# The DRAM scratch of q and k, laid out in the order in which it is read

### What does this kernel compute?

```python
qh = (q @ Wq.T + bq).reshape(N, L, h, d)
kh = (k @ Wk.T + bk).reshape(N, L, h, d)
vh = (v @ Wv.T + bv).reshape(N, L, h, d)
energy = jnp.einsum('nqhd,nkhd->nhqk', qh, kh)
attn = jax.nn.softmax(energy / math.sqrt(d), axis=-1)
out = jnp.einsum('nhql,nlhd->nhqd', attn, vh)
out = out.transpose(0, 2, 1, 3).reshape(N, L, E)
x = x + jnp.tanh(g_xattn[0]) * (out @ Wo.T + bo)   # q from layernorm(x), k and v from the context
...                                                # routed and shared feed-forward
```

### What was edited?

The scratch gets the axes slot, side, high or low half, parity of the head, feature in the head, pair of heads, token. A load then reads, for each of 16 partitions, one contiguous run of 8 KB, where it read eight of 1 KB that lay 32 KB apart. The store of a side becomes four transfers of 128 KB, one for each chunk of `qk_s`; each writes runs of 1 KB that lie 8 KB apart. A side's semaphore counts 64 a batch, not 16.

```diff
-        qk_d = nc.dram_tensor("qk_d", (R, 8, P, L), F32, kind="Internal").ap()
+        qk_d = nc.dram_tensor("qk_d", (R, 2, 2, 2, D, PAIRS, L), F32, kind="Internal").ap()
...
             def half_out(A, side):
                 if A.b > 0:
-                    sp.wait_ge(qk_st[side], A.n(16))
+                    sp.wait_ge(qk_st[side], A.n(64))
                 for done in ((qh_ok, ql_ok), (kh_ok, kl_ok))[side]:
                     sp.wait_ge(done, A.n(1, 1))
-                sp.dma_start(qk_d[A.slot, 4 * side:4 * side + 4].rearrange("c p t -> p c t"),
-                             qk_s[:, 4 * side:4 * side + 4, :].bitcast(F32)).then_inc(qk_st[side], 16)
+                for half in range(2):
+                    for oc in range(EC):
+                        rows = qk_d[A.slot, side, half][:, :, oc * PAIRS // EC:(oc + 1) * PAIRS // EC, :].rearrange("q d s t -> s q d t")
+                        sp.dma_start(rows, qk_s[:, 4 * side + 2 * half + oc, :].bitcast(F32)).then_inc(qk_st[side], 16)
...
-                        c8 = 4 * side + 2 * half
-                        rows = qk_d[F.slot, c8:c8 + 2].rearrange("c p t -> (c p) t")
-                        rows = rows.rearrange("(s q d) t -> q d s t", q=2, d=D)[par]
+                        rows = qk_d[F.slot, side, half, par]
...
-                    sp.wait_ge(qk_st[1], F.n(16, 16))
-                    sp.wait_ge(qk_st[0], F.n(16, 16))
+                    sp.wait_ge(qk_st[1], F.n(64, 64))
+                    sp.wait_ge(qk_st[0], F.n(64, 64))
...
-                        moved(act, qk_st[side], A.n(16))
+                        moved(act, qk_st[side], A.n(64))
```

### What did one profiled run look like?

How to read it: one execution, slowest core, us unless ns; L and a number is a source line. 1 busy time by engine, 2 the same in 40 slices (tenths; PEclk the granted TensorE clock), 3 DMA queues, 4 the chain that set the end, 5 groups by cost and what they waited for, 6 DMA issues and landing times.

```text
span 904.5 us, 19935 instructions
## 1 busy us (share of the span) xinstructions
PE 806.3 (89%) x7166; PEld 719.4 (80%) x7167; DVE 547.9 (61%) x1182; ACT 413.7 (46%) x695; POOL 376.4 (42%) x384
## 2 busy tenths in 40 slices
PE   2478999999999998862799999999999999999993
PEld 2355777777777776552699999999999999999993
DVE  5266788888888888564434434353534334676764
ACT  5227777666766766620233333333333333333340
POOL 4424435666665533436214404050532312454543
PEclk9879999999999999975899999999999999999997
DMA  4979999999999994249613323231423113444443
GB/s 152 219 158 183 173 176 211 203 211 207 202 192 211 183 174 92 79 145 325 210 59 128 95 92 95 90 128 58 128 81 104 59 58 98 147 143 147 145 133 105
DMA packets 114633, 131.08 MB, mean 145 GB/s; under 512 B 10641, under 2 KB 106385, under 8 KB 114577
## 3 DMA queue, kind: packets, MB, share of 16 engines
q1 hardware_dynamic: 102432, 97.30, 47.0%
q0 software_dynamic: 10032, 30.94, 10.5%
q10 hardware_dynamic: 2112, 2.10, 0.8%
HBM read 74.99 MB, written 55.05 MB: 144 GB/s over the span
## 4 chain that ended last, share of the span: by engine, by line
PE 57%; issue 12%; DMA 9%; DVE 9%; POOL 7%; SPq 2%; ACT 2%; POOLq 0%; DVEq 0%; ACTq 0%
PE bank L468 9%; PE bank L470 8%; PE bank L469 8%; PE bank_sm L468 6%; PE bank_sm L470 6%; PE bank_sm L469 6%; DMA ygb<-ys_d,ig 4%; PE bank_ss L495 4%; DVE row_max L1079 4%; PE bank_sm L506 3%; PE bank L522 2%; POOL xs_d L1292 2%; DMA q<-qk_d 2%; PE bank_ss L665 2%; POOL yga L1316 2%
## 5 line engine op out<-in xcount | busy, mean ns | idle before, releaser
L1079 DVE TENSOR_REDUCE row_max<-bank_sm 128x4 f32<-128x1024 f32 x128 | 156.6, 1223 | 63.4 <-PE bank_sm L506 57.4
L468 PE MATMUL bank<-xg_h,w_h 128*128 128x256 f32 x600 | 174.2, 290 | 0.0
L470 PE MATMUL bank<-xg_l,w_h 128*128 128x256 f32 x600 | 170.0, 283 | 0.0
L469 PE MATMUL bank<-xg_h,w_l 128*128 128x256 f32 x600 | 169.8, 283 | 0.0
L967 DVE TENSOR_TENSOR gT_l<-gg,gT_h 128x1024 fp32r<-128x1024 f32 x50 | 85.0, 1699 | 97.0 <-ACT gT_h L863 97.0
L760 ACT ACTIVATE probs_T<-bank_ss 128x1024 f32<-128x1024 f32 x128 | 131.2, 1025 | 25.4 <-PE bank_ss L495 25.3
L967 DVE TENSOR_TENSOR xg_l<-bank_ss,xg_h 128x512 fp32r<-128x512 f32 x50 | 34.6, 692 | 137.0 <-ACT xg_h L851 137.0
L468 PE MATMUL bank_sm<-w_h,gT_h 128*128 128x256 f32 x400 | 113.7, 284 | 2.9 <-DVE gT_l L967 2.9
L469 PEld LDWEIGHTS bank<-xg_h,w_l 128*128 128x128 f32 x600 | 114.6, 191 | 0.0
L468 PEld LDWEIGHTS bank<-xg_h,w_h 128*128 128x128 f32 x600 | 114.6, 191 | 0.0
L470 PEld LDWEIGHTS bank<-xg_l,w_h 128*128 128x128 f32 x600 | 114.2, 190 | 0.0
(11 more groups left out here) (166 smaller groups left out, 1918.8 us busy)
## 6 DMA issues: line engine op xcount, KB each, us to landing
qk_d<-qk_s SPq DMA_DIRECT2D x32, 512.0 KB, 9.4
w_raw<-wall POOLq DMA_DIRECT2D x27, 512.0 KB, 4.1
k<-qk_d SPq DMA_DIRECT2D x96, 128.0 KB, 5.0
q<-qk_d SPq DMA_DIRECT2D x96, 128.0 KB, 7.7
xg<-xs_d SPq DMA_DIRECT2D x34, 256.0 KB, 2.7
ys_d<-y_s SPq DMA_DIRECT2D x34, 256.0 KB, 2.2
x<-x SPq DMA_DIRECT2D x16, 256.0 KB
c_s<-ctxT SPq DMA_DIRECT2D x16, 256.0 KB, 3.5
```

The costliest lines, as they stand in the source:

```text
L468: pe.matmul(out, ah, bh, start=first and k == 0, stop=False)
L469: pe.matmul(out, al, bh, start=False, stop=False)
L470: r = pe.matmul(out, ah, bl, start=False, stop=last and k == n - 1)
L1079: v.tensor_reduce(mx[B.slot][:, :, :].rearrange("p t (r q) -> p r t q", r=2)[:, :, :, p], SM[:, :].rearrange("p (r t k) -> p r t k", r=2, ...
```

### How fast was the old version?

| | before |
|---|---|
| time, median of 3 runs | 907.62 us (906.67 to 909.09) |
| the profiled execution's own time, and its span | 906.31 us, 904.5 us |
| busy: TensorE, VectorE, ScalarE, GpSimd | 89%, 61%, 46%, 42% |
| DMA queue q1 (all of SyncE's transfers) | 102432 packets, 97.30 MB, 47.0% |
| store of a side (`qk_d<-qk_s`), x32, 512 KB | 9.4 us to landing |
| load of k (`k<-qk_d`), x96, 128 KB | 5.0 us to landing |
| load of q (`q<-qk_d`), x96, 128 KB | 7.7 us to landing |

### What did the forecast say?

The prediction took mid-attention to be bound by TensorE and its exchange with VectorE and ScalarE, not by transfers. It summed 907.6 - 4 (net fill gain) + 0.6 to about 904.2 us, range 899.5 to 908.8.

### Faster or slower?

Change in run time: +12.3%.

| | before | after |
|---|---|---|
| time, median | 908.65 us (905.43 to 912.44, 10 runs) | 1025.19 us (1010.26 to 1031.58, 10 runs) |
| ratio, 95% interval | | 1.1225 (1.1173 to 1.1276) |
| profiled execution: its time, span | 906.31 us, 904.5 us | 1015.35 us, 1013.5 us |
| busy: TensorE, VectorE, ScalarE, GpSimd | 89%, 61%, 46%, 42% | 83%, 55%, 41%, 37% |
| load of k, load of q: us to landing | 5.0, 7.7 | 4.7, 7.8 |

What follows compares the result with a forecast made beforehand.

Steps and rivals of the forecast that it cites:

- Attention is bound by TensorE and its partners, not by transfers: Mid-attention: TensorE and its exchange with VectorE and ScalarE bind, TensorE busy 242.20 of 250 us; faster loads gain almost nothing.
- Three more issues a side fall into idle time: Mid-attention: three more store issues a side, 0.43 us each, fall into a queue with idle time.
- The last of four stores is issued 1.3 us later, but is smaller: about 1 us is lost: Fill: the last of four stores is issued 3 x 0.43 = 1.3 us later but is smaller, losing about 1 us.
- The loads go slowly because of 1 KB pieces scattered in DRAM, and 8 KB runs give back 5 us: Fill: with 8 KB runs the last load lands some 5 us after issue instead of 9.90, giving back about 5 us.
- only as a risk: Fill: the 16 destination partitions, which stay, might set the load rate; the chance of this takes some of the gain.
- On the slow side, unchanged loads and later stores cost 3 us, 911 us: Fill grows 1.3 us and a few batches wait for stores, some 3 us in all; slower by over 0.3%: 0.11.

### Why was the prediction wrong?

The main cause of the measured 1025.19 us: **the new stores run on 4 of the 16 DMA engines.** The view in which q and k are now written has four head pairs as its outermost axis. While such stores run alone the DMA share is 0.27 and the rate 96 GB/s, some 24 GB/s an engine. The packets say the same by count: each of the 128 stores carries 4 small packets of 4 bytes besides its data, where a store of the kernel before carries 16. That this axis alone decides was shown on the old layout, in which neither the loads nor the order of the writes changed, but for unused rows that both skip, with the store of a side cut into four transfers throughout:

| outermost axis of a store | stores alone: share, GB/s | small packets a store | period, batches 6 to 15 | time | ratio to before |
|---|---|---|---|---|---|
| 128 | – | 16 | 20.89 us | 911.5 us | 1.0045 |
| 8 | 0.54, 190 | 8 | 22.19 us | 939.65 us | 1.0338 |
| 4 | 0.27, 96 | 4 | 27.72 us | 1024.98 us | 1.1311 |
| 4, new layout (the change) | 0.27, 96 | 4 | 27.25 us | 1025.19 us | 1.1225 |
| 32, new layout | – | 16 | 21.19 us | 918.5 us | 1.0126 |

The runs show this for an outermost axis of 4 or 8 in the view of the scratch, and nothing of it for 32 and 128. How the engines are chosen they don't show, nor what other lengths do.

How this becomes time: the four engines hardly ever rest. Counted over the packet records of the changed kernel between 90 and 340 us, fewer than four packets are in flight in 2.5% of the time, and four to six in 28% (in the kernel before 6% and 3%). For the time that this costs there is an estimate, by rates from the traces: a batch stores 1.05 MB at 96 GB/s (10.9 us), loads 1.57 MB at 131 GB/s (12.0 us), and moves about 1.05 MB of x, the context and the results and 0.52 MB of scattered rows at some 390 GB/s (4.0 us; 385 in the kernel before between 44 and 46 us): 27.0 us, against a measured period of 27.25. The scattered rows came into this sum only after the runs; without them it is 25.6 us. With the loads at the old layout's 126 GB/s the same sum gives 27.4 for the axis of 4 (measured 27.72) and, with 190 GB/s for the stores, 22.0 for the axis of 8 (22.19). With the stores at 372 GB/s, the rate of the kernel before between 44.5 and 46.5 us, where the DMA share was 1.05, it gives 19.3 us, below the 20.95 us of the period before, and so the transfers don't show. The records don't say on which engine a packet ran; that the four are full is inferred from the counts and these sums. One more run supports it: with the row maxima sent through ScalarE's queue TensorE's wait for them fell from 58.8 to 1.8 us, but the kernel still took 1012.6 us, with a period of 27.11 us. The number of SyncE's issues is not the cause, since four stores a side on all engines leave the period at 20.89 us.

The steps of the prediction, one by one:

- *Attention is bound by TensorE and its partners, not by transfers.* Right for the kernel before: with the destinations of the loads spread, the DMA share fell from 0.97 to 0.64 and the period stayed at 20.98 us. What was missed is how little room lay beneath: by the sum above a batch's transfers took 19.3 of 20.95 us.
- *Three more issues a side fall into idle time.* Right in the middle: with the old layout and four transfers the period was 20.89 us.
- *The last of four stores is issued 1.3 us later, but is smaller: about 1 us is lost.* **This is the step that failed.** It took a store of 128 KB to run at the rate of the store of 512 KB, without looking at how the new pattern is dealt to the engines. In the fill the four stores of q took 12.8 us from the first issue, not 3.77 plus 1, and in the middle the stores of each batch lengthened the period from 20.95 to 27.25 us, which the sum had at nothing. Even on all engines the estimate was too small: there four transfers took 8.3 us, and batch 6 came 7.2 us late. While they ran, GpSimd's queue moved all 1.57 MB of the weights for the feed-forward block, against 0.26 MB during the single store.
- *The loads go slowly because of 1 KB pieces scattered in DRAM, and 8 KB runs give back 5 us.* Wrong as well. With 8 KB runs, and stores on all engines, the rate of the loads was 131 GB/s, with 1 KB runs 126, and the last load of q landed 8.86 us after its issue, not 5 (before: 9.90). The 179 GB/s of the kernel before was a mixture: 151 GB/s from 34 to 38 us and 222 from 40 to 44, and SyncE issued two stores, x and a context load in that stretch as well. Putting the same 1 KB pieces into every eighth partition of SBUF instead of 16 neighbours raised it to 219 GB/s, in a stretch that had 151 GB/s before. So the destination set the rate, which the prediction had named only as a risk. And that gain was worth 3.4 us at the first scores and 2.2 us by batch 15, not 5.
- *On the slow side, unchanged loads and later stores cost 3 us, 911 us.* The two conditions came true, and the price was some forty times as high, since this case, too, counted the stores as delayed by their runs in DRAM and not as confined to a quarter of the engines.

What stays open: why the new layout on all engines (918.5 us) isn't as fast as the old one with four transfers (911.5 us), where its stores also read 32 partitions and not 128 and SyncE takes 0.60 us and not 0.44 to issue one; why the weights catch up with four stores in the fill and not with one; and what it is in 16 neighbouring partitions that holds the loads to 126 to 131 GB/s where every eighth partition had 219.

### What carries over to other kernels?

Before a transfer is cut or its view rearranged, look at the outermost axis of the pattern that the instruction carries: 4 and 8 in the view of the scratch confined the stores here (96 and 190 GB/s), 32 and 128 did not. A mean DMA share of about a quarter or a half (0.27 and 0.54) while one kind of transfer ran was the mark of such an axis, and a DMA share that falls while the kernel slows down (here from 0.97 to 0.74) deserves that look first. The count of packets told it too, 4, 8 or 16 a store beyond what the data alone need. Longer runs in DRAM gave only 4% more rate here (131 for 126 GB/s), since they did not set it; where a load fills a few neighbouring partitions, choose the destination first (219 for 151 GB/s here), and only if the loads are waited for at all.

### What did the runs show of the hardware?

- The rate and the DMA share of a store followed its outermost axis: 4 gave 96 GB/s at a share of 0.27, 8 gave 190 GB/s at 0.54, which is about 4 and 8 of 16 engines. A store had 4, 8 or 16 packets of 4 bytes besides its data, with 4, 8, and 32 or 128 outermost.
- A DMA issue can be long: one of SyncE that took 0.39 us took 4.70 us behind four stores with an outermost axis of 4. What it waited for the trace does not name.
- An 8 KB transfer behind such stores in the same queue took 6.66 us to land; issued by ScalarE it was waited for 1.8 us in all, not 58.8.
- Loads into 16 neighbouring partitions ran at 126 (1 KB packets) and 131 GB/s (8 KB) with the share near 1 (1.13 and 1.04); into every eighth partition, with 1 KB packets, at 219 GB/s in a stretch of the fill that had 151 before. A full DMA share says that the engines are occupied, not that they move bytes at their best: at 194 GB/s the share was 0.97 in the one case and 0.64 in the other.
